# Local attention in a twelve-stage model: another order of the round on TensorE and VectorE, the output projection one round later, and new owners of two pairs of PSUM banks

## The chip, the cores and the metric

One core of a Trainium2 chip runs one program. Its five engines (PE is TensorE, DVE VectorE, ACT ScalarE, POOL GpSimd, SP the engine that issues the DMAs here) each work through their own list of instructions in order and meet at semaphores. The metric is the device time of one execution in microseconds (us); lower is better.

## The reference, cut to what matters

The model has four layers; the change touches one stage of one of them, the "feed-forward" part of layer 1. This part is itself a small transformer of depth 6 over 16 sequences of 256 tokens with 128 features, 16 heads of 64, and attention in windows of 32 tokens (each window looks at itself and at the one before):

```python
for i in range(6):
    x = attn_layer(shift_tokens(x), Wqkv[i], q_scale[i], k_scale[i], Wo[i]) + x
    x = ffn_layer(shift_tokens(x), ln_g[i], ln_b[i], W1[i], b1[i], W2[i], b2[i]) + x

def attn_layer(x, Wqkv, qs, ksc, Wo):        # shapes: b, n, heads, 64
    q, k, v = split_into_heads(x @ Wqkv)
    q = l2norm(q) * qs;  k = l2norm(k) * ksc
    q = q * cos * scale + rotate_half(q) * sin * scale
    k = k * cos / scale + rotate_half(k) * sin / scale
    out = local_attention(q, k, v)            # softmax(8 q k^T, masked) v, window 32, looks one window back
    return merge_heads(out) @ Wo
```

## The kernel before

The stage is `local_stage` (lines 1177 to 1721). The six layers are a loop; in each, the attention is cut into 32 **units**: 4 cells of heads (a cell is 4 heads and has its own slice of the projection weights, `wp`, 384 KB, and of the output weights, `wo`, 128 KB) times 8 groups of 512 tokens (two sequences). The cell is the outer index, so unit 8c is the first of cell c. After the 32 units come a layer norm and a gated MLP for the layer, which the change does not touch.

The units are software-pipelined in **rounds** by hand. Every engine runs the same function `rounds`, which calls its own `attn(d, m, p, a, b)`. In round m the flag p stands for the projections and norms of unit m, a for the scores and softmax of unit m-1, and b for everything after the softmax of unit m-2. Rounds 0 and 1 and the two behind the loop (32 and 33) are written out; the loop runs rounds 2 to 31. Nothing but the written order on each engine and the semaphores sets the schedule.

The steps of a round, with the engine, the line of the profile and the names that the text uses:

- `project_qk(0)` and `project_qk(1)` (PE, line 1299): q and k of unit m into the four banks of `s_ps`. ACT squares each (`square`, line 1489), DVE multiplies each by the rotary tables (`turn`, line 1629, four instructions in all), and POOL adds the halves (`sums`, line 1596) into `qr` and `kr`.
- `norms` (PE, 1312): sums of squares into `ssq_ps`; ACT takes their inverse roots (`inverse_norms`, 1500 and 1502); `spread_norms` (PE, 1319) spreads them over partitions, and DVE multiplies `qr` and `kr` by them one round later (`scale_q`, `scale_k`, 1636 and 1641).
- `scores` (PE, 1324 for the mask, 1333 for the products) of unit m-1 into `s_ps`; DVE takes the maximum and subtracts it (`softmax_input`, 1647 and 1649); ACT takes the exponential (`exps`, 1512).
- `project_v` (PE, 1304) of unit m into both banks of `o_ps`; ACT copies it to `vs` (`keep_values`, 1507); SP lays it out by windows in `vw` with ten DMAs (`lay_values`, line 1267) and waits for both `v_ready` and `vw_free`, which is raised when `values(1)` of the unit before has been read. `keep_values` in turn waits for the ten DMAs of the unit before (`vw_loaded`), since they read `vs`.
- `turn_probs` (PE, 1340) transposes the exponentials of unit m-2 into `st_ps`; ACT copies them (`keep_probs`, 1483); `values(0)` and `values(1)` (PE, 1349) multiply them with `vw`; DVE divides by the row sums (`keep_out`, 1655 and 1659); `turn_out(0)` and `turn_out(1)` (PE, 1356) transpose the result; ACT copies it (`keep_turned`, 1495); `project` (PE, 1361) applies `wo`, and DVE adds the result to the residual (`add_attn`, 1664).

PE's order in a full round is: turn_probs, project_qk(0), values(0), project_qk(1), turn_out(0), values(1), norms, scores, turn_out(1), project_v, project, spread_norms. DVE's order is: scale_q, scale_k, keep_out(0), turn(0), turn(1), keep_out(1), softmax_input, add_attn. ACT's is: keep_probs twice, square twice, keep_turned(0), inverse_norms, keep_turned(1), keep_values, exps.

SP also loads the weights. At the end of a cell it issues the next `wp` once `v_done` says that the last `project_v` of the cell has read the old one, and behind the ten `vw` DMAs that it issues in the same round; `project_qk(0)` of the next round waits for it.

PSUM has eight banks of 2 KB per partition: `s_ps` has four, `st_ps` and `o_ps` two each. Before, `st_ps` holds the transposed probabilities (both banks), `ssq_ps` and `y_ps` (the result of `project`; both in bank 1) and `turn_ps` (bank 0); `o_ps` holds the attention output of both halves b, the spread norms and `project_v`.

Of the kernel before, what the change touches and what calls it, by code (L numbers as in the profile page):

```python
# [15 lines left out]
SEQ = 256  # L16
# [1160 lines left out]
def local_stage(nc, R, name, W):  # L1177
# [6 lines left out]
    with Stage(nc, name) as s:  # L1184
# [23 lines left out]
        mx, rden = s.sb("mx", [128, 4, 4]), s.sb("rden", [128, 4, 2])  # L1208
# [21 lines left out]
        ssq_ps, y_ps = st_ps[:, 1, 0:SEQ], st_ps[:, 1, :]  # L1230
        turn_ps = st_ps[:, 0, :].rearrange("p (k t) -> p k t", k=2)
        s_all = s_ps[:, :, 0:256]

        def rounds(engine, d, body):

            body(d, 0, p=True, a=False, b=False)
            body(d, 1, p=True, a=True, b=False)
            with engine.Fori(2, UNITS) as m:
                body(d, m, p=True, a=True, b=True)
            body(d, UNITS, p=False, a=True, b=True)  # L1240
            body(d, UNITS + 1, p=False, a=False, b=True)
# [51 lines left out]
        def _(pe):  # L1293
# [21 lines left out]
            def spread_norms():  # L1315
                for b in range(2):
                    for a in range(2):
                        rows = slice(64 * a, 64 * a + 64)
                        mm = pe.matmul(o_ps[:, a, b * SEQ:(b + 1) * SEQ], sel_b[rows, b, :], rn[rows, :], start=True, stop=True)
# [23 lines left out]
            def values(b):  # L1343
                for m in range(4):
                    t, p = divmod(m, 2)
                    for i in range(4):
                        for slot in range(2):
                            rows = slice(64 * slot, 64 * slot + 64)
                            mm = pe.matmul(o_ps[32 * i:32 * i + 32, slot, m * 65:m * 65 + 65], et[rows, b, m * 128 + 32 * i:m * 128 + 32 * i + 32],  # L1349
# [3 lines left out]
            def turn_out(b):  # L1353
                for m in range(4):
                    t, p = divmod(m, 2)
                    mm = pe.transpose(turn_ps[:, p, t * 128:t * 128 + 128], on[:, b, m * 128:(m + 1) * 128], ident[:, :])  # L1356
                mm.then_inc(sem["turn_done"], 1)

            def project():
# [4 lines left out]
            def attn(d, m, p, a, b):  # L1364
                u = d * UNITS + m
                g = m if isinstance(m, int) else m & 7
                if b:
                    pe.wait_ge(sem["e_ready"], START + u - 1)
                    pe.wait_ge(sem["ot_ready"], START + 2 * u - 4)
                    pe.wait_ge(sem["y_added"], START + u - 2)  # L1370
                    turn_probs()
                if p:
# [4 lines left out]
                    else:  # L1377
                        pe.wait_ge(sem["qm_ready"], START + u)
                    project_qk(0, g)
                if b:  # L1380
                    pe.wait_ge(sem["et_ready"], START + 2 * u - 3)
                    pe.wait_ge(sem["vw_loaded"], START + 160 * (u - 1))
                    pe.wait_ge(sem["k_ready"], START + (u if p or a else u - 1))
                    pe.sem_inc(sem["values_begun"], 1)
                    values(0)
                if p:
# [551 lines left out]
```

## Time and profile before

| | |
|---|---|
| Median of 3 runs | 8038.73 us (8036.68 to 8059.53) |
| The profiled execution, its own time | 8045.68 us |
| The profiled execution, span from first to last instruction | 8043.7 us |
| Busy, share of the span: PE, PE weight loads, DVE, ACT, POOL | 83%, 49%, 52%, 39%, 18% |
| TensorE clock granted, mean over the span | 0.895 of full speed |
| Stretch of the six layers | about 2117 to 6430 us |

The span is that of one execution; the median is over others. The busy shares are means over twelve stages with different limits, so the rows further down are read from the stage that is changed. In a row of the timeline the first number is the start in us from the span's start, the second the time from the start of the first to the end of the last of the merged instructions, then the engine, the line, the operation, what it writes and reads, and the count; in brackets stands how long the engine had been idle before it and what ended that.

### The profile page before, as it was taken

The numbers are of one execution on the slowest core, as the hardware profiler recorded it, in microseconds if no ns is written. First come the engines' busy times: TensorE is split into PE (matmuls) and PEld (weight loads), VectorE is DVE, ScalarE is ACT, GpSimd is POOL, SyncE is SP. The second block draws the span as 40 slices with busy tenths as digits, with TensorE's granted clock in tenths as the row PEclk, the third lists the DMA queues.
The fourth block names the chain that finished last, engine by engine and source line by source line (L and its number), as shares of the span: only waits on it lengthen the run. The fifth ranks groups of instructions, "written<-read, shape, count | busy, mean of one in ns | idle before, by whom it ended". The sixth has DMA issues, their size and how long they took to land. (4 is left out here: it accounts for less than half of the span.)

```text
span 8043.7 us, 245711 instructions
## 1 busy us (share of the span) xinstructions
PE 6654.2 (83%) x104073; PEld 3940.0 (49%) x104074; DVE 4179.5 (52%) x6555; ACT 3135.1 (39%) x5611; POOL 1480.7 (18%) x1195
## 2 busy tenths in 40 slices
PE   7997997777799889889988997998899777588676
PEld 3444664444466456546645663664566322255222
DVE  3443113444466456646645663665566367244677
ACT  4554333223333443343343434344343345322333
POOL 1222000111233133213312330331233000000111
PEclk8998997666799899999989998999999877799777
DMA  0000000000122122202212220221122000000000
GB/s 24 0 0 21 0 0 4 0 0 0 34 59 58 27 56 57 60 24 59 58 32 51 58 59 24 58 59 38 46 58 57 12 4 0 5 16 0 8 0 10
DMA packets 415654, 229.10 MB, mean 28 GB/s; under 512 B 35096, under 2 KB 408480, under 8 KB 414760
## 3 DMA queue, kind: packets, MB, share of 16 engines
q1 hardware_dynamic: 415536, 227.35, 11.2%
q8 instruction: 95, 1.56, 0.1%
q14 instruction: 23, 0.19, 0.0%
HBM read 33.43 MB, written 2.10 MB: 4 GB/s over the span
## 5 line engine op out<-in xcount | busy, mean ns | idle before, releaser
L1596 POOL TENSOR_TENSOR ffn_qr<-ffn_mn 128x512 f32<-128x512 f32 x384 | 479.2, 1269 | 2406.7 <-PE ffn_s_ps L1333 2370.9
L1629 DVE TENSOR_TENSOR ffn_mn<-ffn_s_ps,ffn_tab 128x1024 f32<-128x1024 f32 x768 | 885.3, 1215 | 37.9 <-ACT ffn_sq L1489 37.7
L1299 PE MATMUL ffn_s_ps<-ffn_xs,ffn_wp 128*128 (+1 forms) x1536 | 756.1, 617 | 55.9 <-ACT ffn_xs L1476 52.6
L1333 PE MATMUL ffn_s_ps<-ffn_kr,ffn_qr 32*32 32x64 f32 x49152 | 606.8, 226 | 36.3 <-issue 36.3
L389 ACT ACTIVATE attn_e<-attn_st_ps 128x512 f32<-128x512 f32 x768 | 416.9, 594 | 515.9 <-PE attn_st_ps L309 512.9
L1495 ACT ACTIVATE ffn_ot<-ffn_st_ps 128x512 f32<-128x512 f32 x384 | 228.2, 594 | 964.6 <-PE ffn_st_ps L1356 964.6
L1489 ACT ACTIVATE ffn_sq<-ffn_s_ps 128x1024 f32<-128x1024 f32 x384 | 393.3, 1024 | 533.9 <-PE ffn_s_ps L1299 533.9
L1333 PEld LDWEIGHTS ffn_s_ps<-ffn_kr,ffn_qr 32*32 32x32 f32 x49152 | 541.5, 103 | 111.0 <-issue 80.2
L1647 DVE TENSOR_REDUCE ffn_mx<-ffn_s_ps 128x16 f32<-128x1024 f32 x192 | 235.2, 1225 | 627.9 <-PE ffn_s_ps L1333 627.9
L992 PE MATMUL ffn_h_ps<-ffn_xs,ffn_w 128*128 128x512 f32 x1024 | 484.3, 620 | 33.2 <-ACT ffn_xs L1033 24.6
L1596 POOL TENSOR_TENSOR ffn_kr<-ffn_mn 128x512 f32<-128x512 f32 x384 | 481.4, 1275 | 0.3 <-DVE ffn_mn L1629 0.3
L456 DVE TENSOR_REDUCE attn_negmax<-attn_s_ps 128x4 f32<-128x1024 f32 x384 | 452.3, 1221 | 13.8 <-PE attn_s_ps L264 13.1
L1299 PEld LDWEIGHTS ffn_s_ps<-ffn_xs,ffn_wp 128*128 128x128 f32 x1536 | 266.9, 193 | 275.8 <-issue 259.3
L1361 PE MATMUL ffn_st_ps<-ffn_ot,ffn_wo 128*128 128x512 f32 x768 | 380.4, 619 | 8.8 <-ACT ffn_ot L1495 8.8
L1002 PEld LDWEIGHTS ffn_y_ps<-ffn_w,ffn_h 128*128 128x128 f32 x3072 | 360.6, 192 | 53.6 <-issue 51.7
L1089 DVE SCALAR_TENSOR_TENSOR ffn_acc<-ffn_y_ps,ffn_cs,ffn_acc 128x128 f32<-128x128 f32 x512 | 144.2, 344 | 462.2 <-PE ffn_y_ps L1002 462.2
L1304 PE MATMUL ffn_o_ps<-ffn_wp,ffn_xv 128*128 128x256 f32 x1536 | 375.8, 389 | 0.0
L1349 PEld LDWEIGHTS ffn_o_ps<-ffn_vw,ffn_et 64*32 64x32 f32 x24576 | 271.5, 107 | 187.0 <-issue 186.8
L1002 PE MATMUL ffn_y_ps<-ffn_w,ffn_h 128*128 128x128 f32 x3072 | 361.0, 275 | 0.0
L1324 PE MATMUL ffn_s_ps<-consts_bf 128*128 128x256 bf16 x768 | 115.6, 272 | 287.9 <-DVE ffn_mn L1629 287.9
L1349 PE MATMUL ffn_o_ps<-ffn_vw,ffn_et 64*32 64x65 f32 x24576 | 335.0, 227 | 10.2 <-DVE ffn_kr L1641 8.8
L420 POOL MEMSET attn_mpad<- 128x512 bf16 x3 | 1.6, 525 | 1846.9 <-POOLq L69 1846.9
(258 smaller groups left out, 11646.7 us busy)
## 6 DMA issues: line engine op xcount, KB each, us to landing
ffn_vw<-ffn_vs SPq DMA_DIRECT2D x1152, 130.0 KB
ffn_vw<-ffn_vs SPq DMA_DIRECT2D x384, 65.0 KB
ffn_vw<-ffn_vs SPq DMA_DIRECT2D x384, 32.5 KB
ffn_wp<-f_wp SPq DMA_DIRECT2D x25, 384.0 KB, 3.0
ffn_w<-f_w SPq DMA_DIRECT2D x3, 2048.0 KB
ffn_wm<-f_wm SPq DMA_DIRECT2D x6, 580.5 KB, 3.7
ffn_wo<-f_wo SPq DMA_DIRECT2D x24, 128.0 KB, 2.0
x_res<-x_t SPq DMA_DIRECT2D x1, 2048.0 KB
```

Source lines behind the costliest of these rows:

```text
L389: act.activation(e[:, u % 2, j, :], st_ps[:, j % 2, :], ACT.Exp, scale=scale).then_inc(e_ready, 1)
L456: ve.tensor_reduce(dst, src, X_AXIS, ALU.max, negate=True).then_inc(max_ready, 1)
L992: pe.matmul(h_ps[:, i, :], w1[:, ex, i * 128:(i + 1) * 128], xs[:, :], start=True, stop=True).then_inc(h_done, 1)
L1002: mm = pe.matmul(y_ps[:, ex % 2, t * D:(t + 1) * D], h[:, ex % 2, c, t * 128:(t + 1) * 128], w2[:, ex, c, :], start=(c == 0), stop=(c == H ...
L1299: mm = pe.matmul(s_ps[:, 2 * a + z, :], w_qk[:, a, z, :], xs[:, at_group(g)], start=True, stop=True)
L1304: mm = pe.matmul(o_ps[:, tb // 2, (tb % 2) * 256:(tb % 2) * 256 + 256], xv[:, tb * 128:(tb + 1) * 128], wv, start=True, stop=True)
L1333: mm = pe.matmul(s_ps[32 * i:32 * i + 32, j, at:at + 64], qr[rows, z, b * SEQ + 32 * w:b * SEQ + 32 * w + 32], kr[rows, z, b, 32 * w:32 * ...
L1349: mm = pe.matmul(o_ps[32 * i:32 * i + 32, slot, m * 65:m * 65 + 65], et[rows, b, m * 128 + 32 * i:m * 128 + 32 * i + 32], vw[rows, 8 * b + ...
L1361: mm = pe.matmul(y_ps, wo[:, p * 128:(p + 1) * 128], ot[:, p, :], start=(p == 0), stop=(p == 1))
L1489: act.activation(sq[:, a, :, :], s_ps[:, 2 * a:2 * a + 2, :], ACT.Square).then_inc(sem["sqk_ready" if a else "sqq_ready"], 1)
L1596: add = pool.tensor_tensor(dst, two(mn[:, a, 0, z, :]), two(mn[:, a, 1, 1 - z, :]), ALU.add)
L1629: op = ve.tensor_tensor(both(mn[:, a, k, :, :]), both(s_ps[:, 2 * a:2 * a + 2, :]), tab[:, a, k, :, :].unsqueeze(2).to_broadcast([128, 2, ...
```

## The change

The order of a full round becomes, on PE: project_qk(0), project_qk(1), turn_probs, project_out (of unit m-3), norms, values(0), values(1), scores, turn_out(0), turn_out(1), project_v, spread_norms. On DVE: scale_q, scale_k, turn(0), turn(1), add_attn (of unit m-3), keep_out(0), keep_out(1), softmax_input. On ACT: square twice, keep_probs twice, inverse_norms, keep_turned twice, exps, keep_values. POOL and SP keep their order.

`project` becomes `project_out` and runs in the round after, under a new flag o; for this one more round (2) is written out in front of the loop, which now runs from 3 to 31, and the last unit's projection stands at the very end of round 33. In PSUM the halves b = 0 and b = 1 of the attention output go to `st_ps` and `o_ps`, the two turned halves each get a bank of `st_ps`, the spread norms move to `st_ps`, and `ssq_ps` and `y_ps` to `o_ps`. `rden` gets two halves. The waits follow the new owners. The core of the diff (the lines of each engine's `attn`, and those that name another bank):

```diff
...
 ot = s.sb("ot", [128, 2, GT])
-mx, rden = s.sb("mx", [128, 4, 4]), s.sb("rden", [128, 4, 2])
+mx, rden = s.sb("mx", [128, 4, 4]), s.sb("rden", [128, 2, 4, 2])
...
 both = lambda ap: ap.rearrange("p x (b t) -> p x b t", b=2)
-ssq_ps, y_ps = st_ps[:, 1, 0:SEQ], st_ps[:, 1, :]
-turn_ps = st_ps[:, 0, :].rearrange("p (k t) -> p k t", k=2)
+ssq_ps, y_ps = o_ps[:, 0, 0:SEQ], o_ps[:, 1, :]
+turn_ps = [st_ps[:, b, :].rearrange("p (k t) -> p k t", k=2) for b in range(2)]
+pv_ps = [st_ps[:, :, 0:260], o_ps[:, :, 0:260]]
...
 
-    body(d, 0, p=True, a=False, b=False)
-    body(d, 1, p=True, a=True, b=False)
-    with engine.Fori(2, UNITS) as m:
-        body(d, m, p=True, a=True, b=True)
-    body(d, UNITS, p=False, a=True, b=True)
-    body(d, UNITS + 1, p=False, a=False, b=True)
+    body(d, 0, p=True, a=False, b=False, o=False)
+    body(d, 1, p=True, a=True, b=False, o=False)
+    body(d, 2, p=True, a=True, b=True, o=False)
+    with engine.Fori(3, UNITS) as m:
+        body(d, m, p=True, a=True, b=True, o=True)
+    body(d, UNITS, p=False, a=True, b=True, o=True)
+    body(d, UNITS + 1, p=False, a=False, b=True, o=True)
...
                 rows = slice(64 * a, 64 * a + 64)
-                mm = pe.matmul(o_ps[:, a, b * SEQ:(b + 1) * SEQ], sel_b[rows, b, :], rn[rows, :], start=True, stop=True)
+                mm = pe.matmul(st_ps[:, a, b * SEQ:(b + 1) * SEQ], sel_b[rows, b, :], rn[rows, :], start=True, stop=True)
...
                     rows = slice(64 * slot, 64 * slot + 64)
-                    mm = pe.matmul(o_ps[32 * i:32 * i + 32, slot, m * 65:m * 65 + 65], et[rows, b, m * 128 + 32 * i:m * 128 + 32 * i + 32],
+                    mm = pe.matmul(pv_ps[b][32 * i:32 * i + 32, slot, m * 65:m * 65 + 65], et[rows, b, m * 128 + 32 * i:m * 128 + 32 * i + 32],
...
             t, p = divmod(m, 2)
-            mm = pe.transpose(turn_ps[:, p, t * 128:t * 128 + 128], on[:, b, m * 128:(m + 1) * 128], ident[:, :])
+            mm = pe.transpose(turn_ps[b][:, p, t * 128:t * 128 + 128], on[:, b, m * 128:(m + 1) * 128], ident[:, :])
         mm.then_inc(sem["turn_done"], 1)
 
-    def project():
+    def project_out(d, m, u):
+        pe.wait_ge(sem["ot_ready"], START + 2 * u + 2)
+        pe.wait_ge(sem["v_ready"], START + (d * UNITS + UNITS if isinstance(m, int) else u + 3))
+        pe.wait_ge(sem["y_added"], START + u)
+        pe.wait_ge(sem["wo_loaded"], START + 16 * (d * NC + (NC - 1 if isinstance(m, int) else m >> 3) + 1))
...
 
-    def attn(d, m, p, a, b):
+    def attn(d, m, p, a, b, o):
         u = d * UNITS + m
         g = m if isinstance(m, int) else m & 7
-        if b:
-            pe.wait_ge(sem["e_ready"], START + u - 1)
-            pe.wait_ge(sem["ot_ready"], START + 2 * u - 4)
-            pe.wait_ge(sem["y_added"], START + u - 2)
-            turn_probs()
...
             else:
-                pe.wait_ge(sem["qm_ready"], START + u)
+                pe.wait_ge(sem["km_ready"], START + u)
             project_qk(0, g)
-        if b:
-            pe.wait_ge(sem["et_ready"], START + 2 * u - 3)
-            pe.wait_ge(sem["vw_loaded"], START + 160 * (u - 1))
-            pe.wait_ge(sem["k_ready"], START + (u if p or a else u - 1))
-            pe.sem_inc(sem["values_begun"], 1)
-            values(0)
-        if p:
-            if not b:
-                pe.wait_ge(sem["km_ready"], START + u)
             project_qk(1, g)
         if b:
-            pe.wait_ge(sem["on_ready"], START + 2 * u - 3)
-            pe.wait_ge(sem["et_ready"], START + 2 * u - 2)
-            turn_out(0)
-            values(1)
+            pe.wait_ge(sem["e_ready"], START + u - 1)
+            if a:
+                pe.wait_ge(sem["k_ready"], START + u)
+            else:
+                pe.wait_ge(sem["ot_ready"], START + 2 * u - 4)
+            turn_probs()
+        if o:
+            project_out(d, m - 3, u - 3)
...
             pe.wait_ge(sem["sqk_ready"], START + u + 1)
+            if a:
+                pe.wait_ge(sem["v_ready"], START + u)
             norms()
+        if b:
+            pe.wait_ge(sem["et_ready"], START + 2 * u - 2)
+            pe.wait_ge(sem["v_ready"], START + (u if a else u - 1))
+            pe.wait_ge(sem["vw_loaded"], START + 160 * (u - 1))
+            pe.sem_inc(sem["values_begun"], 1)
+            values(0)
+            if p:
+                pe.wait_ge(sem["ln_ready"], START + u + 1)
+            pe.wait_ge(sem["y_added"], START + (d * UNITS if not o else u - 2))
+            pe.sem_inc(sem["values_begun"], 1)
+            values(1)
...
         if b:
-            pe.wait_ge(sem["on_ready"], START + 2 * u - 2)
-            pe.wait_ge(sem["ot_ready"], START + 2 * u - 3)
-            turn_out(1)
+            for half in range(2):
+                pe.wait_ge(sem["on_ready"], START + 2 * u - 3 + half)
+                turn_out(half)
         if p:
             pe.wait_ge(sem["xv_ready"], START + u + 1)
-            if a:
+            if not b:
+                pe.wait_ge(sem["ln_ready"], START + u + 1)
+            project_v(u)
+            pe.wait_ge(sem["rn_ready"], START + u + 1)
+            if b:
+                pe.wait_ge(sem["ot_ready"], START + 2 * u - 2)
+            elif a:
                 pe.wait_ge(sem["k_ready"], START + u)
-            project_v(u)
-        if b:
-            pe.wait_ge(sem["ot_ready"], START + 2 * u - 2)
-            if p:
-                pe.wait_ge(sem["ln_ready"], START + u + 1)
-            pe.wait_ge(sem["wo_loaded"], START + 16 * (d * NC + (NC - 1 if isinstance(m, int) else (m - 2) >> 3) + 1))
-            project()
-        if p:
-            pe.wait_ge(sem["rn_ready"], START + u + 1)
-            pe.wait_ge(sem["v_ready"], START + u + 1)
             spread_norms()
+        if not p and not a:
+            project_out(d, m - 2, u - 2)
...
             act.wait_ge(sem["wo_done"], START + u)
-        act.activation(ot[:, :, b * SEQ:(b + 1) * SEQ], turn_ps, ACT.Copy).then_inc(sem["ot_ready"], 1)
+        act.activation(ot[:, :, b * SEQ:(b + 1) * SEQ], turn_ps[b], ACT.Copy).then_inc(sem["ot_ready"], 1)
...
 
-    def attn(d, m, p, a, b):
+    def attn(d, m, p, a, b, o):
         u = d * UNITS + m
+        if p:
+            square(u, 0)
+            square(u, 1)
...
         if p:
-            square(u, 0)
-            square(u, 1)
+            inverse_norms(u)
         if b:
             keep_turned(u - 2, 0)
-        if p:
-            inverse_norms(u)
-        if b:
             keep_turned(u - 2, 1)
+        if a:
+            exps(u - 1)
         if p:
             keep_values(u)
-        if a:
-            exps(u - 1)
...
 
-    def attn(d, m, p, a, b):
+    def attn(d, m, p, a, b, o):
...
         ve.wait_ge(sem["qa_ready"], START + u + 1)
-        ve.scalar_tensor_tensor(qr[:, :, :], o_ps[:, 0, :].unsqueeze(1).to_broadcast([128, 2, GT]), 8e12, qr[:, :, :],
+        ve.scalar_tensor_tensor(qr[:, :, :], st_ps[:, 0, :].unsqueeze(1).to_broadcast([128, 2, GT]), 8e12, qr[:, :, :],
...
         ve.wait_ge(sem["ka_ready"], START + u + 1)
-        ve.scalar_tensor_tensor(kr[:, :, :, 32:KS], two(o_ps[:, 1, :]).unsqueeze(1).to_broadcast([128, 2, 2, SEQ]), 1e12, kr[:, :, :, 32:KS],
+        ve.scalar_tensor_tensor(kr[:, :, :, 32:KS], two(st_ps[:, 1, :]).unsqueeze(1).to_broadcast([128, 2, 2, SEQ]), 1e12, kr[:, :, :, 32:KS],
...
     def keep_out(u, b):
-        out = o_ps[:, :, 0:260].rearrange("p s (m d) -> p m s d", m=4)
+        out = pv_ps[b].rearrange("p s (m d) -> p m s d", m=4)
         ve.wait_ge(sem["vw_free" if b else "pv_done"], START + u + b + 1)
-        ve.reciprocal(rden[:, :, :], out[:, :, :, DH]).then_inc(sem["rden_ready"], 1)
+        ve.reciprocal(rden[:, b, :, :], out[:, :, :, DH]).then_inc(sem["rden_ready"], 1)
...
         ve.tensor_tensor(on[:, b, :].rearrange("p (m s d) -> p m s d", m=4, s=2), out[:, :, :, 0:DH],
-                         rden[:, :, :].unsqueeze(3).to_broadcast([128, 4, 2, DH]), ALU.mult).then_inc(sem["on_ready"], 1)
+                         rden[:, b, :, :].unsqueeze(3).to_broadcast([128, 4, 2, DH]), ALU.mult).then_inc(sem["on_ready"], 1)
...
 
-    def attn(d, m, p, a, b):
+    def attn(d, m, p, a, b, o):
...
             scale_k(u - 1)
-        if b:
-            keep_out(u - 2, 0)
...
             turn(u, 1)
+        if o:
+            add_attn(u - 3, m - 3 - (UNITS - NG) if isinstance(m, int) else (m - 3) & 7)
         if b:
+            keep_out(u - 2, 0)
...
             softmax_input(u - 1)
-        if b:
-            add_attn(u - 2, m - 2 - (UNITS - NG) if isinstance(m, int) else (m - 2) & 7)
+        if not p and not a:
+            add_attn(u - 2, m - 2 - (UNITS - NG))
```

## Rows read from the trace of the kernel before

**Rows 1.** The steady stretch 2900 to 3240: busy us (count) by engine, clock, DMA share, GB/s.

```profile
2900.00:3240.00 340.00, 312.25 (x8464) 207.54 (x8464) 219.12 (x244) 134.43 (x187) 104.79 (x95) 1.00 0.24 58
```

**Rows 2.** Waits in 2900 to 3240: us in total, times, longest us.

```profile
PE ffn_s_ps L1324 <- DVE ffn_mn L1629: 27.7, 18, 1.5
```

**Rows 3.** PE timeline of one full round.

```profile
2997.54 1.13 PE L1319 MATMUL ffn_o_ps<-ffn_rn,ffn_sel_b 64*128 64x256 f32 x8
2998.66 1.09 PE L1340 MATMUL ffn_st_ps<-ident,ffn_e 128*128 128x128 f32 x8
2999.59 1.88 PE L1299 MATMUL ffn_s_ps<-ffn_xs,ffn_wp 128*128 x4
3001.40 0.86 PE L1349 MATMUL ffn_o_ps<-ffn_vw,ffn_et 64*32 64x65 f32 x64
3002.19 1.98 PE L1299 MATMUL ffn_s_ps<-ffn_xs,ffn_wp 128*128 x4
...
3004.54 0.86 PE L1349 MATMUL ffn_o_ps<-ffn_vw,ffn_et 64*32 64x65 f32 x64
3005.38 1.07 PE L1312 MATMUL ffn_st_ps<-ffn_sq,ffn_sel 128*32 128x256 f32 x16
3007.99 0.60 PE L1324 MATMUL ffn_s_ps<-consts_bf 128*128 128x256 bf16 x4 [1.54 <-DVE ffn_mn L1629]
3008.52 3.15 PE L1333 MATMUL ffn_s_ps<-ffn_kr,ffn_qr 32*32 32x64 f32 x256
...
3012.10 1.89 PE L1304 MATMUL ffn_o_ps<-ffn_wp,ffn_xv 128*128 128x256 f32 x8
3013.82 1.88 PE L1361 MATMUL ffn_st_ps<-ffn_ot,ffn_wo 128*128 128x512 f32 x4
3015.64 1.14 PE L1319 MATMUL ffn_o_ps<-ffn_rn,ffn_sel_b 64*128 64x256 f32 x8
```

**Rows 4.** PE timeline: `spread_norms` of rounds 2 and 31 of the second layer.

```profile
2870.99 1.14 PE L1319 MATMUL ffn_o_ps<-ffn_rn,ffn_sel_b 64*128 64x256 f32 x8
...
3395.42 1.14 PE L1319 MATMUL ffn_o_ps<-ffn_rn,ffn_sel_b 64*128 64x256 f32 x8
```

**Rows 5.** Timeline of DVE and ACT: one round, and round 0 of the second layer.

```profile
2997.92 0.69 DVE L1664 TENSOR_TENSOR xn_res<-xn_res,ffn_st_ps 128x512 f32 x1 [1.81 <-PE ffn_st_ps L1361]
...
3001.59 1.02 ACT L1489 ACTIVATE ffn_sq<-ffn_s_ps 128x1024 f32<-128x1024 f32 x1 [1.15 <-PE ffn_s_ps L1299]
...
3003.24 4.61 DVE L1629 TENSOR_TENSOR ffn_mn<-ffn_s_ps,ffn_tab 128x1024 f32<-128x1024 f32 x4
...
2819.42 1.02 ACT L1489 ACTIVATE ffn_sq<-ffn_s_ps 128x1024 f32<-128x1024 f32 x1 [1.62 <-PE ffn_s_ps L1299]
...
2820.56 4.62 DVE L1629 TENSOR_TENSOR ffn_mn<-ffn_s_ps,ffn_tab 128x1024 f32<-128x1024 f32 x4 [5.54 <-ACT ffn_sq L1489]
```

**Rows 6.** DMAs: issues, busy share in 3013.0 to 3013.6, a wait for them, `wp`.

```profile
3005.44 6.72 SPq L1267 DMA_DIRECT2D ffn_vw<-ffn_vs  x10
...
3013.00:3013.60 0.60, 0.60 (x4) 0.53 (x3) 0.60 (x1) 0.00 (x0) 0.60 (x2) 1.00 0.05 11
...
2869.82 1.02 ACT L1507 ACTIVATE ffn_vs<-ffn_o_ps 128x1024 f32<-128x1024 f32 x1 [1.78 <-DMA ffn_vw<-ffn_vs]
...
ffn_wp<-f_wp SPq DMA_DIRECT2D x25, 384.0 KB, 3.0
```

**Rows 7.** POOL timeline: `sums(0)` of the same round.

```profile
3011.83 2.50 POOL L1596 TENSOR_TENSOR ffn_qr<-ffn_mn 128x512 f32<-128x512 f32 x2 [12.58 <-PE ffn_s_ps L1333]
```

**Rows 8.** PE timeline at the edges of the first and second layer.

```profile
2694.28 1.23 PE L1333 MATMUL ffn_s_ps<-ffn_kr,ffn_qr 32*32 32x64 f32 x92 [2.24 <-issue]
...
2826.51 1.13 PE L1319 MATMUL ffn_o_ps<-ffn_rn,ffn_sel_b 64*128 64x256 f32 x8 [1.29 <-ACT ffn_vs L1507]
...
2850.59 3.77 PE L1299 MATMUL ffn_s_ps<-ffn_xs,ffn_wp 128*128 x4 [4.59 <-ACT ffn_xs L1476]
...
2866.14 0.69 PE L1333 MATMUL ffn_s_ps<-ffn_kr,ffn_qr 32*32 32x64 f32 x44 [1.52 <-issue]
```

## The prediction

> **What bounds the kernel now.** I read the busy times of the steady stretch first. The reader is to see that PE works 312.25 of 340 us at the full clock, DVE 219 and ACT 134 [rows 1]: PE is the busiest engine, and 27.75 us of its time are idle. The list of waits says where: PE's mask matmul in front of `scores` waits for DVE's `turn`, 18 times, 27.7 us in all, which is 1.54 us in every round [rows 2]. No other wait of PE is worth a line. The timeline of PE gives the order and the price of each step: a round is 18.10 us (2997.54 to 3015.64), packed but for that one hole [rows 3]. Over the 29 rounds from `spread_norms` of round 2 to that of round 31 it is (3395.42 - 2870.99) / 29 = 18.084 us [rows 4].
>
> The hole is a ring through two engines: `scores` end, PE does turn_out(1), project_v, project and spread_norms, DVE scales q and k, waits for `values(0)`, divides, and only then does the 4.61 us of `turn`, for which `scores` wait.
>
> **The change on PE.** No instruction is added to a steady round or taken from it; only order and banks change. What PE needs if it never waits is 18.10 - 1.54 = 16.56 us, less about 0.14, since some starts before also held a short wait (`spread_norms` to `turn_probs` 1.12 [rows 3], of which DVE's add was one cause: 2997.92 + 0.69 ends 0.05 before PE starts [rows 5]; 1.06 is my estimate without it). I take 16.42. The sheet of a new round, with zero at the start of project_qk(0), by start-to-start times of rows 3: project_qk(0) 0; project_qk(1) 1.81; turn_probs 3.63; project_out 4.56; norms 6.38; values(0) 7.4; values(1) 8.2; mask 9.0; scores 9.55; turn_out twice to 13.6; project_v 13.6; spread_norms 15.35; end 16.42.
>
> **The waits of the new round**, one by one.
> - `turn(0)` needs `square(0)`, not `values(0)` any more. square starts 2.00 after project_qk(0) (2999.59 to 3001.59) and turn 1.14 after square (2819.42 to 2820.56) [rows 3, 5]: 3.14. The two turns hold DVE for 4.61 less an overlap of 0.09, to 7.66. `scores` would be ready to start at 9.0, so the 1.54 us hole is gone.
> - What is late next is `add_attn`, queued behind both turns on DVE. `values(1)` now writes the bank in which `y_ps` lies and waits for it. An add at 7.66 lets PE go 0.74 later, as 2997.92 to 2998.66 before [rows 3, 5]: 8.40, against 8.2. This is a new stall of about 0.2 (0 to 0.5) us a round, with scores, both turn_outs, project_v and spread_norms queued behind it.
> - `keep_out` twice lies under the mask and `scores` (3.6 us on PE); `softmax_input` lies under turn_out, project_v and spread_norms (3.8 us); keep_probs lies under project_out. POOL starts `sums` 3.31 after the first product of `scores` (3008.52 to 3011.83) and takes 2.5 for q and 2.5 for k [rows 3, 7]: 13.1 to 18.0, some 0.1 later than scale_k would like, but turn(0) comes after that anyway. These cost nothing; without their cover POOL's would cost 0.1.
> - The ten `vw` DMAs. SP issues them from 0.90 after `values(1)` starts (3004.54 to 3005.44), for 6.72 us, and the DMA engines are almost empty (share 0.05) in 3013.0 to 3013.6 [rows 3, 6]: landed 8.5 to 9.1 after values(1). In the new round this is 8.4 + 9.1 = 17.5. `keep_values` would go at 16.5 (after exps) and so waits 1 us; it ends by 18.5, that is 1.9 in the next round, just ahead of square(0) at 2.0. `norms`, values(0) and project_out ask for it later still.
>
> So the round is 16.42 + 0.22 = 16.65 us. The gain is 18.08 - 16.65 = 1.43 us, times 29 rounds times 6 layers (174 rounds): 249 us. Bounds: no stall at all gives 289, a stall of 0.5 gives 202.
>
> **The weights of the next cell.** SP issues `wp` behind the ten `vw` DMAs. These start at 8.40 + 0.90 = 9.3 and end at 16.0; `wp` goes at 16.2 and lands 3.0 us later [rows 6], at 19.2, while project_qk(0) wants to start at 16.65. Before, the project of 1.82 and turn_probs of 0.93 stood between project_v and project_qk(0) and covered it; now only spread_norms does. PE stands at 16.65 for 2.6 us, or up to 3.5 if the load queues behind the last `vw` packets; I take 2.8. It happens at rounds 8, 16 and 24 of each layer, 18 times: +50 us (0 to +63). The `wo` load moves too: SP now waits for it until the project_out of the next round, at about 6.5, but its next `vw` turn begins at 9.3, so that is free.
>
> **The edges.** Round 2 is written out. In written-out rounds and in the first pass of the loop PE pauses inside `scores` for nothing but its own issue: 1.52 us at 2866, 2.24 at 2694 [rows 8]. One such place more per layer is +1.7. The Trainium skill ("Runtime: NRT & Kernel Launch", section "Instruction fetch mechanics") says that fetching the next instructions is hidden by issue and that kernels prefer full unrolling; by that rule this term would be 0 and the sum 10 us lower. The pauses in the rows stand against it. Near those places the `vw` DMAs are late too (next part), +1.0. spread_norms of rounds 0 and 1 no longer waits 1.29 for keep_values [rows 8], since it writes `st_ps`; in round 0 project_v waits about 0.6 for the logarithm of the norms instead: -1.9. Round 2 has no project and the end has one more, 1.8 against as much, or up to 1.9 more at half the clock: +0.2. Together +1 per layer, +6 in all (-15 to +25).
>
> **The sum**, against the profiled execution: 8045.68 - 249 + 50 + 6 = 7853. The median of the runs shown stands 7 below that execution, so I forecast 7846 us.
>
> **Rivals.**
> - *The DMA ring turns out longer* (the other side: slower). values(1), ten DMAs, keep_values, square(0), turn, add_attn and the next values(1) are now a closed ring: 9.1 + 0.9 (keep_values, 1.02 less an overlap [rows 6]) + 1.14 + 4.52 + 0.74 = 16.4 us, hardly shorter than PE's round. At the first pass of the loop before, keep_values waited for the DMAs until 2869.82 after a values(1) at 2858.23, 11.6 us [rows 6]. If each round saw that, the ring would be 18.9 us, 0.8 longer than now: +143 and the edges, about 8190. It decides for slower from a landing of 10.8 us after values(1) on. Against it: the steady round had 9.1 or less, the late one stood beside a pause of PE for issue [rows 8], and SP's issue rate does not depend on the order. Chance 0.05. A landing between (period 17.0 to 17.6) gives 7900 to 8000: 0.07.
> - *The clock falls at the wait for wp.* PE was idle 4.59 us ahead of 2850.59, and its next four matmuls took 3.77 us against 1.88: 1.2 instead of 2.4 GHz [rows 3, 8]. After the pause of 1.52 at 2866 it stayed at full speed. Mine is 2.8 us, between the two. Each fall would cost about 2.7 us, 18 of them 49: 7895. The Trainium skill ("TensorE: Matmul & The Clock Gate", section "Why this matters for your kernels") warns of just such idle gaps between bursts of matmuls; the row at 2850.59 agrees with it. Chance 0.12.
> - *The wp load costs nothing or little*, because it lands sooner or DVE and not PE sets the round: 7796 to 7820. Chance 0.14.
> - *The change doesn't do what it says*: the 1.54 us only move from in front of `scores` to in front of `values(1)` or `norms`, because something that I have as early is late by 1.3 us. DVE has 219.12 / 340 x 18.08 = 11.7 us of work in a round and ACT 7.1 [rows 1], against 16.65, which speaks against it. About 8040 to 8060. Chance 0.04.
> - My forecast, 7820 to 7880: chance 0.58.
>
> **How the numbers follow.** Range 7785 to 7925: it leaves out the slower ring, the upper part of the middling one and the rival without gain. About 0.3% (24 us) is what a measurement of this kernel can tell from no change. Faster by more than that: 0.58 + 0.12 + 0.14 + 0.07 = 0.91. Within it 0.04. Slower 0.05.
>
> **What would show it right or wrong.** Right: rounds of 16.5 to 16.8 us between two `spread_norms`; no wait of line 1324 for DVE; a small wait of line 1349 for the add of line 1664; in rounds 8, 16 and 24 a wait of line 1299 of 2.5 to 3.5 us with `wp` landing at its end; keep_values released by a DMA in most rounds. Wrong: a round of over 17 us, with keep_values ending after square(0) would like to start (the ring), or project_qk(0) waiting in every round; granted clock under 1.00 in the steady stretch; waits for issue in the loop's later passes.

## The result, and the profile after

The changed kernel takes 7928.94 us (median of 4 runs, 7926.76 to 7939.91) against 8046.83 of the kernel before on the same chip: ratio 0.9855, 95% interval 0.9836 to 0.9875. That is 118 us faster; forecast were 7846 us and 193 us. It lies 4 us above the range. The forecast started from the 8038.73 us shown for the kernel before, and 8046.83 is 8 above that: of the 83 us between 7846 and 7928.94, 75 are missing gain and 8 are that start. Measured again beside later experiments the same kernel gave 7933.46, ratio 0.9872 (0.9857 to 0.9887). The profiled execution took 7928.43 us, with a span of 7926.6 against 8043.7.

Where the 117.1 us between the two spans come from can be read from the starts of the 192 `spread_norms`, since one ends each round of the loop (before to after, sums over the six layers; in brackets the median of one round):

| Rounds | before, us | after, us | difference |
|---|---|---|---|
| 150 plain rounds of the loop | 2712.4 (18.08) | 2494.1 (16.60; the mean is 16.63) | -218.4 |
| 18 rounds that begin a cell (8, 16, 24) | 325.6 (18.09) | 391.2 (21.55) | +65.6 |
| 6 times round 2, now written out | 171.1 (28.60) | 195.7 (32.45) | +24.6 |
| 6 times round 3, now the loop's first pass | 108.4 (18.08) | 126.7 (21.46) | +18.3 |
| 6 times round 1, and all outside the rounds | | | +1.5 and -8.7 |

The last figure is no gain of the change. 8.8 us of it lie ahead of the first and behind the last of these `spread_norms`, almost all in stages that both kernels share; between the layers the two traces agree (709.6 and 709.7 us). The shared stages differ by as much between executions: the start of the first `spread_norms` lies between 2103.0 and 2111.9 us in the ten traces.

The steady stretch, in the columns of [rows 1]; the stretch now holds three weight loads, and PE does 322.59 us of work in it instead of 312.25, at a mean clock just under full:

```profile
2900.00:3240.00 340.00, 322.59 (x8932) 216.58 (x8924) 230.66 (x256) 138.47 (x194) 107.08 (x97) 0.98 0.26 62
```

PE's waits in the same stretch (and one of ACT); the line of [rows 2], the mask waiting for `turn`, is gone, and two new ones stand here:

```profile
ACT ffn_vs L1514 <- DMA ffn_vw<-ffn_vs: 17.8, 19, 1.9
...
PE ffn_s_ps L1301 <- DMA ffn_wp<-f_wp: 10.3, 3, 4.0
...
PE ffn_o_ps L1351 <- DVE xn_res L1670: 6.9, 18, 0.4
```

PE's timeline of the full round that answers to [rows 3]. The lines of the kernel after are: project_qk 1301, project_v 1306, norms 1314, spread_norms 1321, mask 1326, scores 1335, turn_probs 1342, values 1351, turn_out 1358, project_out 1367. `scores` follow the mask, and the mask `values`, without a hole; all that is left is 0.39 us in front of values(1):

```profile
2998.52 1.13 PE L1321 MATMUL ffn_st_ps<-ffn_rn,ffn_sel_b 64*128 64x256 f32 x8
2999.58 3.70 PE L1301 MATMUL ffn_s_ps<-ffn_xs,ffn_wp 128*128 x8
3003.12 1.04 PE L1342 MATMUL ffn_st_ps<-ident,ffn_e 128*128 128x128 f32 x8
3003.99 1.88 PE L1367 MATMUL ffn_o_ps<-ffn_ot,ffn_wo 128*128 128x512 f32 x4
3005.80 1.07 PE L1314 MATMUL ffn_o_ps<-ffn_sq,ffn_sel 128*32 128x256 f32 x16
3006.80 0.86 PE L1351 MATMUL ffn_st_ps<-ffn_vw,ffn_et 64*32 64x65 f32 x64
3008.05 0.85 PE L1351 MATMUL ffn_o_ps<-ffn_vw,ffn_et 64*32 64x65 f32 x64 [0.39 <-DVE xn_res L1670]
3008.84 0.61 PE L1326 MATMUL ffn_s_ps<-consts_bf 128*128 128x256 bf16 x4
3009.38 3.07 PE L1335 MATMUL ffn_s_ps<-ffn_kr,ffn_qr 32*32 32x64 f32 x256
...
3013.31 1.89 PE L1306 MATMUL ffn_o_ps<-ffn_wp,ffn_xv 128*128 128x256 f32 x8
3015.13 1.13 PE L1321 MATMUL ffn_st_ps<-ffn_rn,ffn_sel_b 64*128 64x256 f32 x8
```

DVE and ACT in that round, for [rows 5]: the four `turn` run from 3002.74 to 3007.36, and the add behind them ends at 3007.95, just ahead of values(1) at 3008.05. keep_values begins when the `vw` DMAs are in and ends 0.29 us before `square`:

```profile
3002.74 4.62 DVE L1635 TENSOR_TENSOR ffn_mn<-ffn_s_ps,ffn_tab 128x1024 f32<-128x1024 f32 x4 [0.52 <-ACT ffn_sq L1496]
3007.27 0.68 DVE L1670 TENSOR_TENSOR xn_res<-xn_res,ffn_o_ps 128x512 f32 x1
```

```profile
3000.36 1.03 ACT L1514 ACTIVATE ffn_vs<-ffn_o_ps 128x1024 f32<-128x1024 f32 x1 [0.91 <-DMA ffn_vw<-ffn_vs]
3001.68 1.03 ACT L1496 ACTIVATE ffn_sq<-ffn_s_ps 128x1024 f32<-128x1024 f32 x1 [0.29 <-PE ffn_s_ps L1301]
```

Now a round that begins a cell: SP's queue, then PE. `wp` is issued behind the ten `vw` DMAs and PE stands 3.27 us for it; then the same eight matmuls of project_qk take 5.39 us instead of 3.70:

```profile
3075.33 6.69 SPq L1269 DMA_DIRECT2D ffn_vw<-ffn_vs  x10
3082.47 0.35 SPq L1258 DMA_DIRECT2D ffn_wp<-f_wp  x1
```

```profile
3081.52 1.13 PE L1321 MATMUL ffn_st_ps<-ffn_rn,ffn_sel_b 64*128 64x256 f32 x8
3085.92 5.39 PE L1301 MATMUL ffn_s_ps<-ffn_xs,ffn_wp 128*128 x8 [3.27 <-DMA ffn_wp<-f_wp]
```

The granted clock there (sixth of the values behind the stretch's length, as in [rows 1]) is 0.55 in the 3 us after the wait, that is nearly all at 1.2 GHz:

```profile
3086.00:3089.00 3.00, 3.00 (x4) 1.22 (x5) 0.00 (x0) 0.00 (x0) 0.00 (x0) 0.55 0.00 0
```

Rounds 2 and 3 of the second layer, for [rows 8]. In the written-out round PE pauses three times, once inside `values(1)` and twice inside `scores`, with only its own issue named as the cause; what comes next is at half speed (project_v 3.50 us instead of 1.89). Round 3 pauses once more:

```profile
2827.80 6.63 PE L1301 MATMUL ffn_s_ps<-ffn_xs,ffn_wp 128*128 128x512 f32 x8 [5.85 <-ACT ffn_xs L1483]
...
2839.90 0.46 PE L1351 MATMUL ffn_o_ps<-ffn_vw,ffn_et 64*32 64x65 f32 x32 [2.03 <-issue]
...
2844.12 1.95 PE L1335 MATMUL ffn_s_ps<-ffn_kr,ffn_qr 32*32 32x64 f32 x128 [1.58 <-issue]
2848.39 0.87 PE L1335 MATMUL ffn_s_ps<-ffn_kr,ffn_qr 32*32 32x64 f32 x37 [2.33 <-issue]
...
2850.95 3.50 PE L1306 MATMUL ffn_o_ps<-ffn_wp,ffn_xv 128*128 128x256 f32 x8
...
2865.86 1.64 PE L1335 MATMUL ffn_s_ps<-ffn_kr,ffn_qr 32*32 32x64 f32 x128 [0.28 <-issue]
2870.14 1.53 PE L1335 MATMUL ffn_s_ps<-ffn_kr,ffn_qr 32*32 32x64 f32 x112 [2.64 <-issue]
```

Over the six layers (2000 to 6400), PE's waits for its own issue in `scores` were, before and then after (with the wait for `wp` and the new pause in `values(1)`):

```profile
PE ffn_s_ps L1333 <- issue: 36.3, 18, 2.8
```

```profile
PE ffn_s_ps L1335 <- issue: 64.3, 40, 2.9
...
PE ffn_s_ps L1301 <- DMA ffn_wp<-f_wp: 59.0, 18, 4.0
...
PE ffn_o_ps L1351 <- issue: 13.3, 6, 2.6
```

What ends these pauses can be read from the DMA queue that carries instructions (q8 in the profile). While PE pauses in the written-out round three packets start on it (window 2836 to 2849; packets, MB, share):

```profile
q8 instruction: 3, 0.05, 1.9%
```

By the trace's own records they end at 2838.60, 2842.67 and 2847.15, and PE goes on at 2839.90, 2844.12 and 2848.39, 1.2 to 1.5 us behind each. The same holds for all 180 pauses over 1.4 us in rounds 1 to 3 of the ten traces: each ends 1.2 to 1.65 us after the end of such a packet. In steady rounds the queue is nearly silent: between 3000 and 3240 it carries no packet. So these pauses are, as far as the profile can show it, PE waiting for instructions that are still being loaded.

### The profile page after: what moved, and what is told of

The parts are those of the page before. It is cut to its first block and busy times, and to the rows that moved or that the text cites. A ratio compares the mean times of both kernels' runs of the same rounds, so it can differ in the third digit from the quotient of the medians.

```text
span 7926.6 us, 245448 instructions
## 1 busy us (share of the span) xinstructions
PE 6645.9 (84%) x104074; PEld 3957.7 (50%) x104074; DVE 4195.6 (53%) x6555; ACT 3136.5 (40%) x5611; POOL 1481.7 (19%) x1195
## 3 DMA queue, kind: packets, MB, share of 16 engines
q8 instruction: 114, 1.87, 0.1%
## 5 line engine op out<-in xcount | busy, mean ns | idle before, releaser
L1502 ACT ACTIVATE ffn_ot<-ffn_st_ps 128x512 f32<-128x512 f32 x384 | 210.9, 595 | 1099.8 <-PE ffn_st_ps L1358 1099.8
L1301 PEld LDWEIGHTS ffn_s_ps<-ffn_xs,ffn_wp 128*128 128x128 f32 x1536 | 297.4, 204 | 499.9 <-issue 464.6
L1642 DVE SCALAR_TENSOR_TENSOR ffn_qr<-ffn_st_ps,ffn_qr 128x1024 f32<-128x1024 f32 x192 | 235.2, 1225 | 289.9 <-PE ffn_st_ps L1321 289.9
L1367 PE MATMUL ffn_o_ps<-ffn_ot,ffn_wo 128*128 128x512 f32 x768 | 374.1, 611 | 4.1 <-ACT ffn_ot L1502 4.1
L992 PEld LDWEIGHTS ffn_h_ps<-ffn_xs,ffn_w 128*128 128x128 f32 x1024 | 195.4, 200 | 244.5 <-issue 241.7
L1306 PEld LDWEIGHTS ffn_o_ps<-ffn_wp,ffn_xv 128*128 128x128 f32 x1536 | 292.3, 201 | 42.8 <-issue 7.8
```

The lines of the kernel that those rows point to most:

```text
L992: pe.matmul(h_ps[:, i, :], w1[:, ex, i * 128:(i + 1) * 128], xs[:, :], start=True, stop=True).then_inc(h_done, 1)
L1301: mm = pe.matmul(s_ps[:, 2 * a + z, :], w_qk[:, a, z, :], xs[:, at_group(g)], start=True, stop=True)
L1306: mm = pe.matmul(o_ps[:, tb // 2, (tb % 2) * 256:(tb % 2) * 256 + 256], xv[:, tb * 128:(tb + 1) * 128], wv, start=True, stop=True)
L1367: mm = pe.matmul(y_ps, wo[:, p * 128:(p + 1) * 128], ot[:, p, :], start=(p == 0), stop=(p == 1))
L1642: ve.scalar_tensor_tensor(qr[:, :, :], st_ps[:, 0, :].unsqueeze(1).to_broadcast([128, 2, GT]), 8e12, qr[:, :, :], ALU.min, ALU.mult).then_ ...
```

## The experiments

The readings that the experiments tell apart: **A**, the steady round is as forecast, and the time missing is lost (1) at the load of `wp`, as the wait and the half clock behind it, and (2) in the written-out round and the pass behind it, by PE's supply of instructions (they arrive later than PE could execute them). **B**, the rival, is in each case that the named cause is not it and the new order itself loses the time; the expectations say what that means for each run. All ratios are to the kernel before on the same chip, by medians of five executions (four for the last run). e1 to e4 are compared with the first measurement of the changed kernel, 7928.94 us; e5 to e7 with its repetition beside them, 7933.46.

### e1_before_peeled: round 2 written out in the kernel before

```diff
-    with engine.Fori(2, UNITS) as m:
+    body(d, 2, p=True, a=True, b=True)
+    with engine.Fori(3, UNITS) as m:
```

> The kernel before with nothing changed but that round 2 is written out in front of the loop, which then runs from 3. Theory A (instruction supply): a written-out full round is some 1100 PE instructions that come in for the first time, in blocks, slower than PE uses them, so rounds 2 and 3 together grow from 46.7 us by 5 to 9 us in each of 6 layers: 30 to 55 us slower than before, ratio 1.004 to 1.007, and the instruction queue has about 19 more packets. Theory B (the new order of the round costs the time at the edges): only one more pause of about 1.7 us a layer, 10 us, ratio 1.001.

Measured: 8072.36 us, ratio 1.0041 (1.0028 to 1.0055), that is +33 us by the medians (22 to 44). By the trace, whose execution was the fastest of the five (8053.39, the others 8068.92 or more), the rounds give less: round 2 fell from 171.1 to 163.2 in sum, round 3 rose from 108.4 to 126.6 (median 21.35 instead of 18.08), and the plain rounds stayed at 18.09: +10 for both. Waits of `scores` for issue rose from 36.3 to 45.5 us. The instruction queue has 114 packets instead of 95, as A had it. Round 2 keeps its pause and round 3 gets one more. In the changed kernel the write-out goes with more: there the pauses of these two rounds add up to 50 us, here to 23, before to 13. The old order has other waits in a round (the pass before `scores` waits 1.44 us for `turn`, for one), and the instructions can arrive under them; that this makes the difference is argued, not shown. The run does not decide between the readings: its median is what A forecast (30 to 55 us), the rounds of its trace are what B did (10). The other 23 us do not show in this trace and stay open; the mean granted clock of the other four executions is lower too, 0.893 to 0.896 against 0.898.

### e2_split_wp: `wp` in two parts, each loaded when its own columns are free

```diff
+ sp.wait_ge(sem["k_done"], START + first + NG)
+ load_p(d * NC + c + 1, 0)          # q and k columns, 256 KB
+ lay_values(first + NG - 2)
...
- load_p(d * NC + c + 1)
+ load_p(d * NC + c + 1, 1)          # v columns, 128 KB
```

> The changed kernel, with the load of the next cell's weights in two parts: the columns for q and k as soon as the last project_qk(1) of the cell has read them, those for v after the last project_v as now. Theory A (PE waits for wp, then runs at half clock for some us): rounds 8, 16 and 24 fall from 21.5 to about 16.6 us, 18 times 4.9 to 5.1, so 88 to 92 us off, about 7840 us. Theory B (the clock falls there for the density of the new round and not for the wait): those rounds keep at least the 1.7 us of half clock, so at most 60 us off. The steady round stays 16.60.

Measured: 7843.81 us, ratio 0.9749 (0.9735 to 0.9763), 85 us below the changed kernel. The 18 rounds that begin a cell take 298.9 us instead of 391.2, 16.61 each like any other; no wait for a weight load is left, and project_qk runs at full clock. Round 16 of the second layer again (it begins at 3063.35 here): the part for q and k is issued 12.7 us before PE needs it, the part for v behind the ten `vw` DMAs:

```profile
3051.74 0.35 SPq L1259 DMA_DIRECT2D ffn_wp<-f_wp  x1
3057.19 6.69 SPq L1270 DMA_DIRECT2D ffn_vw<-ffn_vs  x10
3064.09 0.43 SPq L1259 DMA_DIRECT2D ffn_wp<-f_wp  x1
```

```profile
3063.35 1.13 PE L1327 MATMUL ffn_st_ps<-ffn_rn,ffn_sel_b 64*128 64x256 f32 x8
3064.41 3.70 PE L1307 MATMUL ffn_s_ps<-ffn_xs,ffn_wp 128*128 x8
```

A holds for part (1): the load's lateness cost 92 us, 5.1 for each of 18. B is out: the rounds are as dense as in the changed kernel, and the granted clock is 1.00 in all 18. The edit makes the load that PE waits for both earlier and smaller; which of the two was needed was not tried.

### e3_early_out: project_out ahead of turn_probs, the add between the two turns

```diff
 # PE
             project_qk(1, g)
+        if o:
+            project_out(d, m - 3, u - 3)
...
             turn_probs()
-        if o:
-            project_out(d, m - 3, u - 3)
 # DVE: turn(u, 0), add_attn, turn(u, 1) instead of turn(u, 0), turn(u, 1), add_attn
```

> The changed kernel, with project_out ahead of turn_probs on PE and add_attn between the two turns on DVE. Theory A (values(1) waits for the add that is queued behind both turns): that wait of 0.39 us goes, the steady round falls from 16.60 to 16.40 to 16.45 us, 25 to 35 us off, about 7900 us. Theory B (the 0.39 us only cover what PE would lose there anyway, or scores now wait for the later turn(1)): the round stays at 16.60 or more.

Measured: 7850.74 us, ratio 0.9764 (0.9749 to 0.9779), 78 below the changed kernel; 25 to 35 were expected. The plain round is 16.12 us (2422.1 / 150 = 16.15 in the mean), 0.48 shorter, and the 150 plain rounds alone give 72 us. A holds, at twice its price. values(1) no longer waits and starts 0.75 after values(0), where it was 1.25:

```profile
2949.78 1.13 PE L1321 MATMUL ffn_st_ps<-ffn_rn,ffn_sel_b 64*128 64x256 f32 x8
...
2958.07 0.86 PE L1351 MATMUL ffn_st_ps<-ffn_vw,ffn_et 64*32 64x65 f32 x64
2958.82 0.85 PE L1351 MATMUL ffn_o_ps<-ffn_vw,ffn_et 64*32 64x65 f32 x64
...
2965.89 1.14 PE L1321 MATMUL ffn_st_ps<-ffn_rn,ffn_sel_b 64*128 64x256 f32 x8
```

So PE's own work is 16.1 us, not the 16.42 of my sheet, and the wait for the add cost 0.48, not 0.22.

This run also has shorter waits for `wp`, and the clock falls behind them just as well. In round 8 of the second layer:

```profile
2933.02 5.39 PE L1301 MATMUL ffn_s_ps<-ffn_xs,ffn_wp 128*128 x8 [2.42 <-DMA ffn_wp<-f_wp]
```

Of its six waits between 2.42 and 2.82 us, five are followed by matmuls at the half clock and one (2.79) is not.

### e4_loop2: the changed order with no round 2 written out

The loop begins at 2 again. Its first project_out works on `ot` set to zero, so that a projection of zeros is added once per layer.

```diff
-    body(d, 2, p=True, a=True, b=True, o=False)
-    with engine.Fori(3, UNITS) as m:
+    with engine.Fori(2, UNITS) as m:
...
+    act.activation(ot[:, :, :], sq[:, 0, :, :], ACT.Copy, scale=0.0).then_inc(sem["ot_zeroed"], 1)
```

> The changed kernel with no third written-out round: the loop starts at round 2 again, and its project_out and add_attn there work on an ot that ACT has filled with zeros, so that zero is added. One activation of 1024 columns and one projection (1.8 us) more per layer. Theory A (instruction supply of the written-out round, and the half clock that follows its pauses): rounds 2 and 3 together fall from 53.7 us to 43 to 47, 40 to 60 us off in 6 layers, about 7880 us, and the instruction queue has about 19 packets less. Theory B (the new order): they stay at 52 to 55 us.

Measured: 7885.43 us, ratio 0.9808 (0.9795 to 0.9821), some 40 below the changed kernel. Round 3 falls from 126.7 to 99.9, a plain 16.64 each; round 2 from 195.7 to 189.4 only: 33 us together. The trace is that of the fastest of the five executions (7873.00). Of the rest in it, 8 us are between the layers and 19 in the rounds of `wp` (371.9 instead of 391.2): the waits there are as long, 58.3 us in all, but half of them are followed by no half clock at all, this one for instance:

```profile
3063.98 3.69 PE L1300 MATMUL ffn_s_ps<-ffn_xs,ffn_wp 128*128 x8 [3.26 <-DMA ffn_wp<-f_wp]
```

By the record of the granted clock 31 us of these rounds are at the half clock, against 82 (a round's length times twice what its mean granted clock lacks to 1). Part of that is no effect of the edit, since the changed kernel itself had 68 when it ran again (e8 below); why it is so few here stays open. Its round 2 still pauses twice inside `scores`, in the layer shown before:

```profile
2815.20 5.94 PE L1300 MATMUL ffn_s_ps<-ffn_xs,ffn_wp 128*128 x8 [6.79 <-ACT ffn_xs L1483]
...
2830.02 1.97 PE L1334 MATMUL ffn_s_ps<-ffn_kr,ffn_qr 32*32 32x64 f32 x128 [1.94 <-issue]
2833.75 0.95 PE L1334 MATMUL ffn_s_ps<-ffn_kr,ffn_qr 32*32 32x64 f32 x46 [1.76 <-issue]
```

So A holds for part (2) as to round 3 and in part as to round 2; together the two take 48.2 us a layer, between the 43 to 47 of A and the 52 to 55 of B. What is left of round 2 (31.4 against 28.6 before) comes with the new order: both halves of project_qk now stand behind the wait for the shifted tokens (37 us over the six layers, 25 before) and run largely at half clock, and the pauses for issue are 24 us even so, against 13.

### e6_shift3: ACT's shifts of the layer's groups 4 to 7 spread over rounds 1 and 2

```diff
-    for g in ((2, 3), (4, 5, 6, 7))[m]:
+    for g in ((2, 3), (4, 5), (6, 7))[m]:
```

> The changed kernel with ACT's shift of token groups 4 to 7 spread over the ends of rounds 1 and 2 (two groups each) instead of all four at the end of round 1; project_qk(0) of round 2 then waits for group 2 alone. Theory A (the long round 2 of 32.4 us holds a wait of some 5.9 us for the shifts and the half clock after it): round 2 falls by 4 to 7 us, 25 to 40 us off in 6 layers, with less half clock there. Theory B (supply of instructions bounds the written-out rounds, and the wait for the shifts only covers it): at most 2 us a layer, since the pauses for issue grow by what the wait loses.

Measured: 7910.91 us, ratio 0.9843 (0.9829 to 0.9856), 23 below the changed kernel beside it. Round 2 falls by 48.7 (195.7 to 147.0), but round 3 rises by 32.4 (126.7 to 159.0): net 16 us, less than the 25 to 40 expected. It is not B's reason either: the pauses for issue in round 2 grow by 4 us only. The wait of 5.85 in front of project_qk has moved a round on, since from round 3 on the loop's project_qk asks for all eight shifted groups. It is 3.25 there, and is again followed by matmuls at half clock (5.39):

```profile
2839.48 1.13 PE L1321 MATMUL ffn_st_ps<-ffn_rn,ffn_sel_b 64*128 64x256 f32 x8
2843.87 5.39 PE L1301 MATMUL ffn_s_ps<-ffn_xs,ffn_wp 128*128 x8 [3.25 <-ACT ffn_xs L1483]
```

### e7_split_early and e5_all: the parts together

e7 is e2 and e3 in one; e5 is e2, e3 and e4.

> The changed kernel with both the wp load in two parts and project_out ahead of turn_probs with the add between the two turns. Theory A (the wait for wp and the wait for the add are two separate costs): the gains add, 18 rounds from 21.6 and 150 rounds from 16.60 all to 16.12 us, so about 98 + 72 us below the changed kernel, a ratio to before of about 0.966. Theory B (with the add out of the way the DMAs of vw or PE's own supply of instructions bounds the round, and the wait for wp only hid it): the rounds 8, 16 and 24 stay over 17 us, or the steady round goes back to 16.4 or more.

> The changed kernel with three edits: wp in two parts, project_out ahead of turn_probs with the add between the turns, and the loop from round 2 with a projection of zeros. Theory A (three separate costs): rounds of 16.12 throughout from round 3 on, rounds 2 and 3 together about 5 us less than in the version with two edits, so some 30 us below that one, a ratio to before of about 0.962. Theory B (they overlap): no more than 10 us below the version with two edits.

Measured: e7 7763.95 us, ratio 0.9662 (0.9649 to 0.9676): the gains of e2 and e3 add up as expected, 170 us (plain rounds and rounds of `wp` both 16.13). e5 7752.74, ratio 0.9650 (0.9637 to 0.9664): the fastest version, 285 us below the kernel before and 2.3% below the changed one measured beside it. It gains only 11 over e7 where I had expected some 30: round 3 is a plain round again (97.3 against 130.0) and round 2 9 us shorter, but the plain rounds and those of `wp` are 16.22 instead of 16.13 and give back 13, and the stretches outside the rounds of its trace are 18 longer. Rounds 1 to 31 alone are 30 shorter, as A had it. Of the 18 outside them, 11 lie in the stretches ahead of the first and behind the last `spread_norms`, almost all of it code that the versions share; the other 7, and the longer plain round, I did not find a reason for.

### e8_after_again: the changed kernel once more

> The changed kernel once more, without any edit, beside the others of this set: a ratio to before of 0.984 to 0.988 by the first measurement (0.9855). It is there so that the experiments can be compared with it on one chip.

Measured: 7933.46 us, as quoted above. Its rounds are those of the first trace (16.60; those of `wp` 21.47; round 2 197.2, round 3 126.0 in sum), so the account does not hang on one execution. One thing differs: the rounds of `wp` are 385.9 us in sum instead of 391.2, with 68 us at the half clock instead of 82. Three of the 18 waits have none behind them, though they are no shorter than the others (3.37, 3.22 and 3.28 us). Here is one, with the granted clock of its round, and after it a round of the first trace with more half clock than most:

```profile
5178.93 3.69 PE L1301 MATMUL ffn_s_ps<-ffn_xs,ffn_wp 128*128 x8 [3.37 <-DMA ffn_wp<-f_wp]
```

```profile
5174.42:5194.48 20.06, 16.30 (x450) 10.94 (x449) 11.81 (x13) 7.18 (x11) 5.51 (x6) 1.00 0.28 69
```

```profile
2942.24:2965.30 23.06, 19.04 (x449) 11.99 (x448) 11.91 (x13) 7.18 (x11) 5.51 (x6) 0.85 0.24 61
```

## Why the prediction came out too low, point by point

- **The hole in front of `scores`: right.** The wait for `turn` is gone from the steady stretch and the mean of a plain round fell from 18.08 to 16.63; over 174 rounds that is 253 us against the 249 forecast. Two errors of the sheet cancel in it, as e3 shows: PE needs 16.1, not 16.42 (in e3 project_qk takes 3.54 against 3.63 in the sheet, project 1.72 against 1.82, `scores` with both turn_outs 3.88 against 4.05; what made these steps longer in the old order was not looked into), and the add costs 0.48, not 0.22. The times on DVE came as forecast: the turns end 7.78 after project_qk(0) starts (forecast 7.66), and values(1) starts at 8.47 (forecast 8.40). But PE was ready for values(1) at 7.97 and not at 8.2: the small wait was measured against a PE that I thought slower than it is. That the round comes out within 0.05 of the forecast is luck to that extent.
- **"Wait for wp 2.8 us × 18 = +50": the step that failed first.** The wait is 59.0 / 18 = 3.28 us, near the top of the 2.6 to 3.5 that I had given: `wp` was issued 0.3 us later than on my sheet and PE went on 3.45 us after that, where I had 3.0 (round 16 above). Behind it PE ran at the half clock, 5.39 instead of 3.70 for project_qk, so one load costs 3.3 + 1.7 + 0.1 = 5.1 us: the 18 cost 92, where my upper bound was 63. e2 gives all of it back. The clock's fall was my rival with a chance of 0.12; the rows had a fall after 4.59 us and none after 1.52 [rows 8], and I placed 2.8 with the second. Had the wait been the 2.8 of the forecast, the fall would most likely have come all the same: it came behind five of six waits of 2.42 to 2.82 us (e3). Its price was put at 2.7 us a fall and is 1.7. The Trainium skill ("TensorE: Matmul & The Clock Gate", "Why this matters for your kernels") warns of just such gaps; the trace agrees, with 0.55 granted after 3.27 us of idling, though not every such gap had this effect (e4, e8).
- **"Edges +6": the step that failed second, and by more.** They cost 53: round 2 +24.6, round 3 26.9 over a plain round (126.7 - 6 × 16.63), round 1 +1.5. My bounds ended at +25. I had priced one more pause at 1.7 us a layer. It is four pauses of 1.6 to 2.6 us in place of one, and the half clock after them (project_v 3.50). Over the six layers PE's waits for issue in `scores` and `values(1)` grew from 36 to 78 us. What I missed is that PE eats this code faster than it arrives, and that the waits which the change removes may have given the instructions time to arrive: in the old order the write-out costs 10 us in the rounds of the trace and 33 by the medians (e1), in the new one it gives back 33 in the rounds when undone (e4). So that the order matters here is likely, but the medians do not show it. The other 20 go with the new order in round 2: a longer wait for the shifted tokens, which spreading the shifts mostly moves (e6), the half clock behind it, and more pauses for issue even without the write-out. The 1.9 us a layer that I took off for rounds 0 and 1 do not show: round 1 came out 1.5 us longer in sum, the stretch from round 31 to the next layer's round 0 the same. The rule of the Trainium skill that I weighed there ("Runtime: NRT & Kernel Launch", "Instruction fetch mechanics": fetch hidden, unrolling preferred) would have put the pauses at 0; the runs are further from it than I was.
- **The DMA ring: right that it does not limit.** keep_values waits 17.8 / 19 = 0.94 us for the `vw` DMAs, forecast 1, and square(0) is not late; keep_values ends 0.29 us ahead of it, on my sheet 0.1. So the ring stood close to PE's round, as forecast. The shorter round of e3 does not test it: with the add between the turns only one turn is left in the ring.
- **The rest.** Outside the rounds the changed kernel was 8.7 us shorter in its trace, which is the difference of two executions and not of the kernels. Together: 4 more gained in the plain rounds, 42 more lost to `wp`, 47 more at the edges, 9 less outside them: 76 us between a forecast gain of 193 and the 117 of the traces. No single rival had this: the fall of the clock alone was to give 7895, and the edges came on top.

## What to carry to other kernels

A wait that a change removes has been hiding things: before a gain per round is multiplied by the number of rounds, list every load, every written-out round and every first pass that lay under it, and give each its own slack in the new order. Where PE will idle for 2.4 us or more ahead of dense matmuls, count the wait and what the half clock can add behind it (here 1.7 us on 3.3, in most cases but not in all). A load that a whole round waits for can be cut by its consumers: with the columns split by who reads them last, 92 us of waiting went away without any change on the compute engines.

## What the runs showed of the hardware

- In written-out code PE's instructions came in blocks. Between two pauses PE does exactly 128 of the small matmuls with their 128 weight loads, 256 instructions, and the starts behind two pauses in a row lie 4.27 (2844.12 to 2848.39), 4.28 (2865.86 to 2870.14) and 3.73 us apart (e4). One such block of `scores` is executed in 1.64 us, so this code is eaten faster than it arrives. The queue for instructions shows packets of 16 KB, 114 of them after (1.87 MB) and 95 before (1.56 MB); in e4 and e5, without the written-out round, they are 95 again. PE goes on 1.2 to 1.65 us after a packet has ended, at each of 180 pauses. From its second pass on, the loop has no such pause, in any of the ten traces.
- Waits of like length for `wp` cost different amounts behind them, within one execution and between two of the same kernel. Of the 18 waits of 3.0 to 4.0 us in the first trace of the changed kernel none was without half clock behind it, of the 18 in its second trace (3.0 to 3.4) three, and of the 18 in e4 (3.0 to 3.4) nine; the time at half clock in these rounds was 82, 68 and 31 us. A round of `wp` took about 20.0 us without it, most often 21.1 to 21.7 with it, and up to 23.1. The length of the wait alone does not tell which: 2.42 us was enough once (e3), 3.37 was not (e8).
